# An attention edge stage in another order: norm sums and power earlier in the step, GpSimd in a loop, one product on VectorE

## The edit

In the attention edge stage, and in what is set up for it:

- VectorE: the sums over the gathered rows and their squares move from behind the division to the very start of the step; variance and epsilon stand ahead of the division and the leaky product. The scaling of the rows stands between the second and the third of the six message products, where it was behind all six, and the reciprocal's epsilon goes behind the sixth.
- VectorE takes over the product `z_rows` (128 x 512) from GpSimd, ahead of the denominator scan.
- ScalarE takes over `neg` (96 x 512) from GpSimd, and copies the indices of the gathers and the scatters to small tiles.
- GpSimd runs a loop of two steps. Its order in a step is now two tiles gathered, the scatters, the power, two tiles gathered.
- TensorE: the two HS products write 96 columns where they wrote 64; only the first 64 are read.
- Setup: larger index tables with zeros at the end, one more constant column.

Left out here are the counts of setup semaphores and the setup of the index tables.

```diff
@@ -139,14 +139,16 @@
         minus_half = sb("minus_half", [128, 4 * T])
         ones_col = sb("ones_column", [128, 1])
         eps_col = sb("epsilon_column", [128, 1])
+        low_col = sb("segment_start_column", [128, 1])
         ones_row = sb("ones_row", [64, GE])
         b1_col = sb("edge_network_bias", [128, 2])
         quarter = sb("quarter_turn", [128, 2, T])
         magic = sb("rounding_constant", [128, 2, T])
         idx_src = sb("gather_index", [128, 2, T], i32)
+        idx_dst = sb("gather_index_dst", [128, 2, T], i32)
         idx_last = sb("scatter_index", [128, 2, T], i32)
         src_i = sb("src_index", [128, EP // TILE + 2 * T], i32)
-        dst_i = sb("dst_index", [128, EP // TILE], i32)
+        dst_i = sb("dst_index", [128, EP // TILE + 2 * T], i32)
         last_i = sb("last_index", [128, EP // TILE], i32)
         y_col = sb("sh_columns", [128, EP // TILE, 4])
         ya_col = sb("sh_times_attr", [128, EP // TILE, 4])
...
@@ -848,56 +852,56 @@
         def attn_gpsimd(eng):
             S = EDGE[1]
             stored(eng, 0)
-            eng.wait_ge(P["clamp"], 1)
-            for s in range(NG + 8):
-                par = s % 2
+            eng.wait_ge(P["clamp"], 3)
+            eng.wait_ge(S["gather_index"], 4)
+
+            def step(s, par):
+                held(eng, N - 1)
 
                 def gather(tiles):
                     for b in tiles:
-                        col = s * T + b
-                        for rows, idx in ((gathered, src_i), (gathered_d, dst_i)):
+                        for rows, idx in ((gathered, idx_src), (gathered_d, idx_dst)):
                             eng.indirect_dma_start(rows[:, par, b, 0:D], None, x_table[1][:, :],
-                                                   bass.IndirectOffsetOnAxis(idx[:, col:col + 1], 0))\
+                                                   bass.IndirectOffsetOnAxis(idx[:, par, b:b + 1], 0))\
                                .then_inc(S["gather1"] if par else S["gather0"], 16)
                 if live(s, 0, NG):
+                    held(eng, s - 1)
+                    apart(eng)
                     wait(eng, S["applied"], s - 1)
                     wait(eng, S["applied_v"], s - 1)
                     gather((0, 1))
                 if live(s, 6, NG):
                     g = s - 6
                     sem = S["scatter1"] if par else S["scatter0"]
-                    eng.wait_ge(S["agg"], g + 1)
+                    held(eng, g + 1)
+                    apart(eng)
+                    eng.wait_ge(S["agg"], at(S["agg"], g + 1))
                     for b in range(T):
-                        col = g * T + b
-                        eng.indirect_dma_start(agg_table[:, :], bass.IndirectOffsetOnAxis(last_i[:, col:col + 1], 0),
+                        eng.indirect_dma_start(agg_table[:, :], bass.IndirectOffsetOnAxis(idx_last[:, par, b:b + 1], 0),
                                                agg_out[:, par, b, :], None, bounds_check=N - 1, oob_is_err=False)\
                            .then_inc(sem, 16)
-                if live(s, 2, NG):
-                    a = s - 2
-                    eng.wait_ge(S["rows1"] if par else S["rows0"], (a - par) * 16 + 32)
-                    wait(eng, S["w_mm"], 6 * a)
-                    eng.tensor_tensor(z_rows[:, :], z_in[:, par, 0, :], z_in[:, par, 1, :], ALU.mult).then_inc(S["z"], 1)
-                if live(s, 0, NG):
-                    gather((2,))
                 if live(s, 1, NG):
                     g = s - 1
-                    eng.wait_ge(S["eps"], g + 1)
+                    held(eng, g + 1)
+                    held(eng, g)
+                    apart(eng)
+                    eng.wait_ge(S["eps"], at(S["eps"], g + 1))
                     wait(eng, S["applied"], g)
                     wait(eng, S["applied_v"], g)
                     eng.tensor_tensor(ln_r[:, :, :, :].rearrange("p a b c -> p (a b c)"),
                                       ln_var[:, :, :, :].rearrange("p a b c -> p (a b c)"), minus_half[:, :], ALU.pow)\
                        .then_inc(S["rstd"], 1)
                 if live(s, 0, NG):
-                    gather((3,))
-                if live(s, 3, NG):
-                    b_ = s - 3
-                    wait(eng, S["carried"], b_)
-                    eng.tensor_scalar(neg[:, :], goes_on[0:96, b_ * GE:b_ * GE + GE], -1.0, 1e30, ALU.add, ALU.mult)\
-                       .then_inc(S["neg"], 1)
+                    gather((2, 3))
+            steps1(eng, step)
 
         def attn_scalar(eng):
             S = EDGE[1]
             eng.wait_ge(P["bias"], 1)
+            eng.wait_ge(P["clamp"], 3)
+            for g in range(2):
+                for to, of in ((idx_src, src_i), (idx_dst, dst_i)):
+                    eng.activation(to[:, g, :], of[:, g * T:g * T + T], ACT.Copy).then_inc(S["gather_index"], 1)
 
             def step(s, par):
                 if live(s, 2, NG):
@@ -910,6 +914,7 @@
                     g = s - 6
                     eng.wait_ge(S["r_mm"], at(S["r_mm"], g + 1))
                     wait(eng, S["scatter1"] if par else S["scatter0"], (g - par) * 32)
+                    eng.activation(idx_last[:, par, :], last_i[:, bass.ds(g * T, T)], ACT.Copy)
                     rows = agg_out[:, par]
                     eng.activation(rows[:, :, 0:64], pbank("R0")[:, 0:256].rearrange("p (t c) -> p t c", c=64), ACT.Copy)
                     eng.activation(rows[:, :, 64:D].rearrange("p t (v m) -> p t v m", m=3),
@@ -921,6 +926,8 @@
                         g, q = s - 1, 1 - par
                         if 0 in tiles:
                             wait(eng, S["gather1"] if q else S["gather0"], (g - q) * 64 + 128)
+                            for to, of in ((idx_src, src_i), (idx_dst, dst_i)):
+                                eng.activation(to[:, q, :], of[:, bass.ds((g + 2) * T, T)], ACT.Copy)
                             wait(eng, S["eps"], g)
                             wait(eng, S["nt"], 3 * (g - 1))
                         for b in tiles:
@@ -958,6 +965,9 @@
                     wait(eng, S["qy"], 2 * g)
                     eng.activation(th[0:64, :], pbank("AV")[64:128, :], ACT.Tanh, scale=0.5)
                     eng.activation(th[64:128, :], pbank("AV")[64:128, :], ACT.Tanh, scale=0.5).then_inc(S["th"], 1)
+                    wait(eng, S["carried"], g)
+                    eng.activation(neg[:, :], goes_on[0:96, bass.ds(g * GE, GE)], ACT.Identity, bias=low_col[0:96, 0:1],
+                                   scale=1e30).then_inc(S["neg"], 1)
                     eng.wait_ge(S["gt_mm"], at(S["gt_mm"], g + 1))
                     wait(eng, S["gated"], g)
                     eng.activation(gt[:, :], pbank("GT", 96), ACT.Tanh, scale=0.5).then_inc(S["gate_t"], 1)
@@ -993,11 +1003,11 @@
                     eng.wait_ge(S["qy"], at(S["qy"], 2 * d + 2))
                     bank_free(eng, s, "HS")
                     bank_free(eng, s, "HV")
-                    eng.matmul(pbank("HS", 64), X("Q1")[0:64, 0:64], q_y[0:64, 0, :], start=True, stop=False)
+                    eng.matmul(pbank("HS", 96), X("Q1")[0:64, 0:96], q_y[0:64, 0, :], start=True, stop=False)
                     eng.matmul(pbank("HV", 96), X("Q1")[64:128, 0:96], q_y[64:128, 0, :], start=True, stop=False)
                     eng.matmul(pbank("HV", 96), X("Q2")[:, 0:96], q_y[:, 1, :], start=False, stop=False)
                     eng.wait_ge(S["vy"], at(S["vy"], 4 * d + 4))
-                    eng.matmul(pbank("HS", 64), X("HD")[0:96, 0:64], vy[:, 1, :], start=False, stop=True)\
+                    eng.matmul(pbank("HS", 96), X("HD")[0:96, 0:96], vy[:, 1, :], start=False, stop=True)\
                        .then_inc(S["hs_mm"], 1)
                     eng.matmul(pbank("HV", 96), V("H0")[0:96, 0:96], vy[:, 0, :], start=False, stop=False)
                     eng.matmul(pbank("HV", 96), V("HF")[0:96, 0:96], vy[:, 2, :], start=False, stop=False)
@@ -1063,6 +1073,23 @@
             eng.memset(a_max[:, :], 0.0).then_inc(S["carry"], 1)
 
             def step(s, par):
+                if live(s, 1, NG):
+                    g, q = s - 1, 1 - par
+                    wait(eng, S["gather1"] if q else S["gather0"], (g - q) * 64 + 128)
+                    wait(eng, S["square"], g)
+                    for side, rows in enumerate((gathered, gathered_d)):
+                        op = eng.tensor_reduce(ln_sum[:, side, :], rows[:, q, :, 0:64], AX.X, ALU.add)
+                    op.then_inc(S["sums"], 1)
+                if live(s, 1, NG):
+                    g = s - 1
+                    eng.wait_ge(S["sums"], at(S["sums"], g + 1))
+                    wait(eng, S["variance"], g)
+                    eng.tensor_tensor(ln_sq[:, :, :], ln_sum[:, :, :], ln_sum[:, :, :], ALU.mult).then_inc(S["square"], 1)
+                if live(s, 2, NG):
+                    a = s - 2
+                    wait(eng, S["rows1"] if par else S["rows0"], (a - par) * 16 + 32)
```

(89 more changed lines are left out.)

## The program it belongs to

```python
s_n, v_n = _equiv_layernorm(s, v, gamma_s, beta_s, gamma_v)      # per row: mean, variance, 1/sqrt
msg_s = (s_n @ Ws_src)[src] + (s_n @ Ws_dst)[dst]                # 64 scalars an edge
msg_v = einsum('ncx,cd->ndx', v_n, Wv_src)[src] + einsum('ncx,cd->ndx', v_n, Wv_dst)[dst]
w1 = rbf @ W_rbf
m1_s, m1_v = _cg_tp(msg_s, msg_v, y0, y1, w1[...])               # products with weights and harmonics
a = leaky(m1_s @ W_alpha) . alpha_dot                            # 4 heads
ex = exp(a - segment_max(a, dst)[dst]); alpha = ex / (segment_sum(ex, dst)[dst] + 1e-16)
val_s = m1_s @ Ws_val;  val_v = (m1_v @ Wv_val) * sigmoid(val_s @ Wg);  val_s = sigmoid(val_s)
m2_s, m2_v = _cg_tp(val_s, val_v, y0, y1, w2_...)
h = concat(m2_s @ Ws_vlin, m2_v @ Wv_vlin)
agg = segment_sum(alpha * h, dst)
out = node + concat(agg_s @ Wps, agg_v @ Wpv)
```

## Baseline

| | before |
|---|---|
| time, median of 3 runs | 4800.03 us (4786.27 to 4830.56) |
| profiled execution, time and span | 4788.48 us, span 4786.7 us |
| granted TensorE clock, mean of the span | 0.877 |
| attention edge stage, about | 1320 to 2350 us |
| busy in 1600 to 1700 us of it: TensorE, VectorE, ScalarE, GpSimd | 95.21, 87.25, 55.73, 80.29 us |
| granted TensorE clock there | 0.98 |

### Profiler output for the unedited kernel

One profiled execution on the slowest core, in us unless ns is written; L12 is line 12 of the kernel. 1 busy time (PEld: TensorE's weight loads), 2 busy tenths in 40 slices (PEclk: granted clock), 3 DMA queues, 4 the chain that ended last, 5 costly groups with the idle time before them and its releaser, 6 DMA issues. The chain is left out here.

```text
span 4786.7 us, 72615 instructions
## 1 busy us (share of the span) xinstructions
PE 3474.0 (73%) x13920; PEld 1697.5 (35%) x13920; DVE 3243.1 (68%) x8491; ACT 2444.3 (51%) x7452; POOL 3225.5 (67%) x3306
## 2 busy tenths in 40 slices
PE   0877787775999999999700577776897767776665
PEld 0333233553344444444300232232664322223544
DVE  0556566774888888888688444444897544445999
ACT  0332234776555555555377433343898333333777
POOL 1566566998687888788466555564687555555888
PEclk9888888998999999999855788897998888888999
DMA  9222224886455555555299322221997222224886
GB/s 395 65 65 64 63 67 157 275 272 188 105 127 125 128 128 125 125 127 128 70 369 371 111 58 63 61 65 53 314 325 236 61 61 60 57 64 124 252 251 214
DMA packets 582482, 713.96 MB, mean 149 GB/s; under 512 B 77680, under 2 KB 407734, under 8 KB 582130
## 3 DMA queue, kind: packets, MB, share of 16 engines
q1 hardware_dynamic: 491446, 533.50, 37.4%
q0 software_dynamic: 84672, 141.06, 11.1%
q10 hardware_dynamic: 6268, 38.40, 1.9%
HBM read 484.47 MB, written 244.35 MB: 152 GB/s over the span
## 5 line engine op out<-in xcount | busy, mean ns | idle before, releaser
L556 POOL DMA_INDIRECT aggregates<-agg_out,scatter_index x588 | 592.6, 1008 | 681.8 <-DVE scatter_index L726 213.2
L1321 ACT ACTIVATE y_chunk<-residual,ln_minus_mean_rstd,ln_rstd 128x160 f32<-128x160 f32 x1568 | 701.9, 550 | 198.9 <-POOL ln_minus_mean_rstd L1394 142.8
L1390 POOL TENSOR_TENSOR ln_rstd<-ln_var_eps,minus_half 128x4 f32<-128x4 f32 x392 | 502.1, 1281 | 101.0 <-ACT ln_var_eps L1330 65.0
L544 POOL DMA_INDIRECT gathered<-x_layer,gather_index x392 | 394.5, 1006 | 131.9 <-issue 119.6
L729 DVE TENSOR_TENSOR vector_times_y<-psum,sh_rows 96x512 f32<-96x512 f32 x147 | 100.8, 686 | 564.0 <-PE psum L657 286.2
L1285 PE MATMUL psum<-self_weights,x_chunk_T 128*128 128x160 f32 (+1 forms) x2352 | 416.1, 321 | 57.4 <-ACT x_chunk_T L1344 54.3
L636 PE MATMUL psum<-identity,scaled_x 128*128 128x128 f32 x588 | 170.0, 318 | 381.0 <-ACT scaled_x L590 343.8
L1486 DVE BATCH_NORM_STATS2 ln_stats<-residual 128x6 f32<-128x160 f32 x1568 | 390.5, 311 | 6.8
L1285 PEld LDWEIGHTS psum<-self_weights,x_chunk_T 128*128 128x128 f32 x2352 | 349.3, 192 | 93.4 <-ACT x_chunk_T L1344 53.7
L663 PE MATMUL psum<-hidden,weights 64*128 64x512 f32 x294 | 206.3, 788 | 179.1 <-ACT hidden L580 90.9
L872 POOL DMA_INDIRECT aggregates<-agg_out,last_index x196 | 247.8, 1264 | 110.2 <-issue 57.9
(11 more groups left out here) (229 smaller groups left out, 10552.2 us busy)
## 6 DMA issues: line engine op xcount, KB each, us to landing
x_layer<-y_chunk SPq DMA_DIRECT2D x294, 320.0 KB, 4.5
x_chunk<-x_layer SPq DMA_DIRECT2D x294, 320.0 KB, 4.5
agg_chunk<-aggregates SPq DMA_DIRECT2D x196, 320.0 KB, 5.6
sh_rows<-in_sh_big SPq DMA_DIRECT2D x49, 768.0 KB
agg_chunk<-aggregates SPq DMA_DIRECT2D x98, 384.0 KB, 5.5
aggregates<-zero_rows ACTq DMA_DIRECT2D x1, 36864.0 KB
x_chunk<-in_x SPq DMA_DIRECT2D x98, 322.0 KB, 3.2
agg_chunk<-aggregates SPq DMA_DIRECT2D x98, 322.0 KB, 3.8
```

Source lines behind the costliest of these rows:

```text
L544: eng.indirect_dma_start(gathered[:, par, b, 0:width], None, x_table[l][:, :], bass.IndirectOffsetOnAxis(idx_src[:, par, b:b + 1], 0))\
L556: eng.indirect_dma_start(agg_table[:, :], bass.IndirectOffsetOnAxis(idx_last[:, q, b:b + 1], 0), agg_out[:, q, b, :], None, bounds_check=N ...
L1321: op = eng.activation(y_out[:, buf, b, :], res[:, buf, b, :], ACT.Identity, bias=shift[:, buf, b:b + 1], scale=rstd[:, buf, b:b + 1])
L1390: eng.tensor_tensor(rstd[:, buf, :], var_eps[:, q, :], minus_half[:, 0:T], ALU.pow)\
```

## On the chip

New time over old: 1.0171, so slower.

The changed kernel takes 4877.67 us, median of 10 runs (4858.18 to 4917.85), against 4800.11 us of the kernel before, measured beside it: a ratio of 1.0171, 95% interval 1.0133 to 1.0208. It is slower by some 78 us; 4722 us was forecast. The profiled execution took 4863.71 us, its span is 4861.9 us and its mean granted clock 0.875 (0.877 before).

A forecast was written before the change was run, and what follows sets the result against it. It took TensorE and VectorE together to bound the attention edge stage, neither alone setting the step. 1.0 + 0.3 + 0.3 = 1.6 us a step, times 49 = 78 us, gave 4722 us; 4650 to 4795 us for 8 in 10.

The forecast's parts named there:

- the part that I had booked as free: Attention edge stage: GpSimd loses the radial product (1.29 us), segment-start goes to ScalarE, where there is room; no term in the sum.
- two products of TensorE that ran one behind the other overlap: TensorE, attention edge stage: with all outputs 96 wide the two Q1 products overlap, about 1.0 us a step.
- The 0.3 us that I had added for later changes of width: TensorE, attention edge stage: perhaps 0.3 us a step more at the later changes of output width, an estimate.
- VectorE breaks even on the product that it takes over: VectorE, edge stage: gains the radial product (0.68 us), out_vectors falls back from 1.39 us towards 0.68; roughly breaks even.
- the power and the scaling of the rows, earlier in the step: Edge stage: power some 2 us earlier, rows applied before the last four products; ScalarE's 2.3 us wait shrinks, counted 0.3 us.
- The strongest way to lose that I had named: Edge stage: four gathers behind the power land late, VectorE stalls about 1.5 us a step, about 4870 us; slower had 0.10.

## Afterwards

### Why the prediction was wrong

The forecast was 4722 us, 1.6 us a step below the kernel before; the kernel took 4877.67 us. The main cause of the loss is the part that I had booked as free: the product of the radial rows, z_rows (128 x 512, 1.29 us), and the segment-start operation, neg (96 x 512, 0.68 us), moved off GpSimd. Made alone in the kernel before, that move made it slower by 1.67% (interval 0.89 to 2.45%), as much as the whole change (1.71%). With GpSimd written out instead of in a loop, both products put back at their old places, and VectorE's new order, the index tiles and the wider products kept, the kernel took 0.9976 of the time before (0.9952 to 0.9999); written out in the same way but without the products back, it took 1.0164. So the move is shown to be the cause; the path from it to the time is shown in part.

The first link is in TensorE's signals, the semaphore changes that tell the other engines that a product is done. In the changed kernel ScalarE's copies of the transposes waited 234.4 us in 900 us of the stage for a signal that came long after the recorded end of the transposes (the profile calls such a wait "remote"), by up to 6.9 us in the step from 1826 to 1838 us. In the kernel before none of these copies' waits ended so:

```profile
ACT normed_T L912 <- remote: 234.4, 39, 9.7
POOL aggregates L880 <- ACT agg_out L920: 128.2, 27, 5.2
```

(waits of the changed kernel, 1400 to 2300 us: us in total, times, longest). The second row is its consequence: ScalarE copies the rows to be scattered behind the transposes, so GpSimd waits in turn. Signals are late when GpSimd's indirect DMAs, its gathers and scatters, follow one another closely: in the changed kernel, of TensorE's signals with at most two such DMAs started in the 6 us before, 2 of 246 were late by over 0.3 us; with four or more, 151 of 173. With GpSimd written out and three small pauses a step between its gathers, all else as changed, the kernel took 1.0104 of the time before (1.0054 to 1.0154), though GpSimd had 3.3 us a step more to do; this took the late signals from 861 to 38 us and the remote waits from 273 us to none. That the two products had been such pauses in the kernel before is how I read this. The late signals don't set the time by themselves: with the products back at their places 109 of 161 signals behind four or more DMAs are still late, and the loss is gone; with the pauses hardly any is late, and the kernel still took 1.0104.

Step by step:

- That two products of TensorE that ran one behind the other overlap when both write 96 columns, for 1.0 us a step, was right. In the kernel before, that alone gave a ratio of 0.9895, 50 us or 1.02 us a step; remote waits fell with it from 56.5 to 6.4 us in 900, so the share of the overlap itself isn't known. The 0.3 us that I had added for later changes of width didn't show.
- That VectorE breaks even on the product that it takes over was right in itself. It costs VectorE 0.69 us, and the division out_vectors, which had waited beside GpSimd's product, fell from 1388 to 707 ns. In the kernel before, the division out_scalars took 1.68 us where it began beside the product on GpSimd (1801.35 against 1801.18), and 0.66 us as a rule. The Trainium skill, SBUF — State Buffer, in "SBUF: two separate sides", says that a VectorE operation with two SBUF inputs and a GpSimd operation that reads SBUF exclude each other for the whole instruction; the trace agrees with that.
- That GpSimd loses work and nothing else comes of it, a cost of nothing in the sum, is the step that failed: made alone, the move cost 1.67%, some 80 us. I took GpSimd as an engine with room, busy in eight tenths, and asked what its work costs VectorE. What that work did between its DMAs, I didn't ask. The kernel before already had the sign: two waits for TensorE, of the copy message_scalars and of the product vector_message, that ended "remote", 56.5 us in 900.
- That the power and the scaling of the rows, earlier in the step, give 0.3 us a step was wrong too. ScalarE's wait for the power did go, from 87.7 to 7.0 us, but VectorE's new order alone, in the kernel before, measured 1.0042 (1.0006 to 1.0077): no gain, a small loss.
- The strongest way to lose that I had named gave 4870 us, near the measured time, but by luck. It said that the gathers would land too late for the sums and squares, for 1.5 us a step. In the changed kernel ScalarE waits only once, 1.4 us, for a gather to land in 900 us. Landings became a wait when GpSimd had more to do: 82.5 us with the pauses, 43.1 us with the products back and the third tile's gathers behind the power. Its sum was wrong as well: 1.5 us in 49 steps is 74 us, which eats the forecast gain of 78 us and gives about 4796 us, not 4870.

The second link, which the prediction didn't have either, is TensorE's clock. The granted clock of 1400 to 2300 us was 0.98 before, 0.95 in the changed kernel, 0.94 with the products moved alone, 0.92 with the pauses, and 0.98 again with the products back at their places. With the products moved alone, TensorE stood idle for 2.48 us and then ran at the lower level (0.50 of full speed, 1.2 GHz) from 1816 to 1822 us; eleven passes of the radial weights took 5.00 us, where twelve took 2.74 us in the next step at 2.4 GHz. TensorE's busy time in a step rose from 22.6 to 23.6 us, about half of the 2.0 us by which the step grew. How much of the loss the clock makes and how much the waits isn't separated.

The loop on GpSimd is not the cause: written out, the changed kernel took 1.0164 (1.011 to 1.0217). Nor is the third tile's place as long as the products are away: with its gathers ahead of the power again the changed kernel took 1.0226 (1.0169 to 1.0282). With the products back it matters: with z_rows directly ahead of the power and the third tile's gathers behind it, the power took 5.25 us in the median instead of 3.5 us and the kernel 1.0093 (1.0052 to 1.0135). Two things differ there, the third tile's place and the longer power, and the share of each isn't measured.

The parts measured alone multiply to 0.9895 x 1.0042 x 1.0167 = 1.010, less than the 1.0164 to 1.0171 of the whole; the interval of the last factor (1.0089 to 1.0245) is wide enough for that, but with the wider products and the earlier rows the late signals also fell on the transposes instead of on message_scalars. Which of the two it is stays open. z_rows moved alone measured 1.0009 (0.9973 to 1.0044), though its remote waits doubled to 117 us; neg wasn't moved alone, so it is open whether the loss needs both products or comes with neg's place. With the products back at their places the kernel took 0.9976, where the wider products and VectorE's order give 0.9895 x 1.0042 = 0.994, uncertain by about 0.005; whether anything else took part of the gain isn't known.

What holds TensorE's signals back is open too. That they come late while indirect DMAs crowd is shown by the trace and by the run with pauses; the path that both would share is not.

### What to carry to other kernels

Before you take work off an engine that also issues indirect DMAs, look at what stands between those DMAs: small operations there may space them, and closing the gaps can cost more than the operations did. A wait that ends "remote" behind an engine that by its records is done is worth following to the semaphore's own change, and worth counting in the kernel before. Look at the granted clock of the stage, not only of the whole span: here that of the span went from 0.877 to 0.875 and that of the stage from 0.98 to 0.95. And change one engine's load at a time: here a gain of 1.05% (the wider products) lay hidden under a loss of 1.67%.

### What the runs showed of the hardware

- TensorE's semaphore changes usually come 14 to 50 ns after the recorded end of a matmul. With four or more indirect DMAs of GpSimd started in the 6 us before, 30 of 93 (before) and 151 of 173 (after) came over 0.3 us late, by up to 9.2 us, while TensorE itself went on.
- After TensorE had stood idle for 2.48 us, its clock was granted at 0.50 of full speed for 1816 to 1822 us; a pass with 512 columns in (each product here is two passes) then took 1.06 to 1.19 us, where it takes 0.59 to 0.69 us at 1.00.
- Two products of 64 rows, one writing 64 columns and one 96, ran one behind the other (1.07 and 1.10 us). With 96 columns both started within 0.01 us and were done in about 1.1 us.
- The power of 128 x 16 numbers on GpSimd took 3.25 us in the median behind a DMA in the kernel before. Directly behind a product on the same engine it took over 5.2 us in 22 of 36 cases and 2.9 to 3.5 us in the other 14; what tells the two apart isn't known. By starts, from 1819.73 to the next DMA at 1825.19 it was 5.46 us, and 3.67 us (1819.29 to 1822.96) with gathers between the two. The Trainium skill, Perfetto Trace Analysis, in "GPSIMD Engine Instruction", advises to time GpSimd by the spacing of starts rather than by the reported length; here the two agree within 0.2 us.
